# GpSimd scales all four heads' probabilities in a fused cross-attention and expert layer

**Trace summary.** How to read it: one execution, slowest core, us unless ns; L and a number is a source line. 1 busy time by engine, 2 the same in 40 slices (tenths; PEclk the granted TensorE clock), 3 DMA queues, 4 the chain that set the end, 5 groups by cost and what they waited for, 6 DMA issues and landing times.

```text
span 363.5 us, 6849 instructions
## 1 busy us (share of the span) xinstructions
PE 324.0 (89%) x2012; PEld 274.0 (75%) x2012; DVE 318.3 (88%) x696; ACT 243.9 (67%) x876; POOL 234.1 (64%) x344
## 2 busy tenths in 40 slices
PE   6668679989999989998999999998999899888895
PEld 5447567868887887787878878887878787777884
DVE  5699998999989998999999998999899989888822
ACT  3569777767776766677777776676767777666501
POOL 4868999767784778466774777467856675335100
PEclk9689999999999999999999999999999999999999
DMA  4831110001000010001000100001000000000000
GB/s 145 307 115 60 49 54 2 0 7 39 1 2 0 17 44 1 2 15 45 1 2 6 52 0 0 0 14 43 0 0 1 32 0 3 0 29 3 0 14 17
DMA packets 6795, 10.20 MB, mean 28 GB/s; under 512 B 1008, under 2 KB 5488, under 8 KB 6768
## 3 DMA queue, kind: packets, MB, share of 16 engines
q1 hardware_dynamic: 6768, 9.88, 8.4%
HBM read 8.83 MB, written 1.05 MB: 27 GB/s over the span
## 4 chain that ended last, share of the span: by engine, by line
DVE 38%; PE 37%; issue 13%; POOL 6%; ACT 4%; DMA 1%; DVEq 0%; POOLq 0%; SPq 0%; ACTq 0%
DVE probs L820 9%; DVE qprod L695 8%; PE ps_tr L951 6%; PE ps_pT L951 6%; PE ps_o L946 4%; DVE smax L782 3%; DVE pT_lo L665 3%; PE ps_o L948 3%; PE ps_o L947 3%; ACT pT_hi L505 2%; PE ps_s L946 2%; PE ps_q L946 2%; PE ps_q L948 2%; PE ps_s L947 2%; DVE w_lo L665 2%
## 5 line engine op out<-in xcount | busy, mean ns | idle before, releaser
L614 ACT ACTIVATE probs<-ps_s,sbias,qscale 128x256 f32<-128x256 f32 x128 | 70.9, 562 | 41.7 <-DVE sbias L789 41.7
L951 PE MATMUL ps_pT<-ident,probs 128*128 128x128 f32 x256 | 40.3, 280 | 19.9 <-DVE probs L820 18.4
L248 POOL TENSOR_TENSOR qrot<-qprod 128x256 f32<-128x256 f32 x31 | 22.9, 738 | 48.9 <-DVE qprod L695 48.9
L951 PEld LDWEIGHTS ps_pT<-ident,probs 128*128 128x128 f32 x256 | 28.4, 140 | 34.2 <-DVE probs L820 31.9
L434 POOL TENSOR_TENSOR probs<-probs,rsums 128x512 f32<-128x512 f32 x32 | 34.0, 1062 | 26.3 <-DVE rsums L900 26.3
L665 DVE TENSOR_TENSOR pT_lo<-ps_pT,pT_hi 128x512 fp32r<-128x512 f32 x64 | 43.3, 686 | 8.6 <-ACT pT_hi L505 8.5
L820 DVE TENSOR_SCALAR probs<-probs,rsums 128x256 f32<-128x256 f32 x64 | 48.0, 790 | 0.9
L505 ACT ACTIVATE pT_hi<-ps_pT 128x512 fp32r<-128x512 f32 x64 | 38.0, 593 | 13.5 <-PE ps_pT L951 13.1
L695 DVE TENSOR_TENSOR qprod<-ps_q,q_tab 128x512 f32<-128x512 f32 x64 | 41.0, 682 | 1.7 <-PE ps_q L948 0.4
L782 DVE TENSOR_REDUCE smax<-ps_s 128x2 f32<-128x512 f32 x64 | 41.0, 681 | 0.0
L946 PE MATMUL ps_s<-kT_lo,qT_hi 128*128 128x256 f32 x128 | 38.6, 302 | 0.6 <-DVE qT_lo L665 0.6
(11 more groups left out here) (169 smaller groups left out, 1017.7 us busy)
## 6 DMA issues: line engine op xcount, KB each, us to landing
w_raw<-in_weights SPq DMA_DIRECT2D x10, 512.0 KB, 4.8
x_ln<-in_x SPq DMA_DIRECT2D x8, 128.0 KB, 2.1
ctx_raw<-in_ctxT SPq DMA_DIRECT2D x8, 128.0 KB, 2.1
x_res<-in_x SPq DMA_DIRECT2D x8, 128.0 KB, 2.1
out<-later_tokens SPq DMA_DIRECT2D x8, 128.0 KB, 1.9
ffn_in_w<-in_experts_in SPq DMA_DIRECT2D x1, 136.0 KB, 6.5
norm_w<-in_norms SPq DMA_DIRECT2D x1, 128.0 KB, 6.6
up_w<-in_experts_out SPq DMA_DIRECT2D x1, 128.0 KB, 7.4
```

What stands on the lines that cost most here:

```text
L614: ins = a_.activation(probs[:, h, :], ps_s[h // 2][:, (h % 2) * KEYS:(h % 2 + 1) * KEYS], ACT.Exp, bias=sbias[:, h:h + 1], scale=qscale[:, ...
L951: return t_.matmul(out, src, ident[:, :], is_transpose=True, start=True, stop=True)
```

**Old kernel.**

| what | value |
|---|---|
| time, median of 3 runs | 369.32 us (365.84 to 369.38) |
| span of the profiled execution, first to last instruction | 363.5 us |
| TensorE busy | 324.0 us (89%) |
| VectorE busy | 318.3 us (88%) |
| ScalarE busy | 243.9 us (67%) |
| GpSimd busy | 234.1 us (64%) |
| mean granted TensorE clock | 0.986 of full speed |
| chain that ended last, by engine | VectorE 38%, TensorE 37%, issue 13%, GpSimd 6%, ScalarE 4% |

**Reference program.**

```python
q = rope(rms_norm(ln(x) @ Wq.T), pos)                 # 16 heads
k = rope(rms_norm(concat(ctx, ln(x)) @ Wk.T), pos2)   # 4 heads, 256 keys
v = concat(ctx, ln(x)) @ Wv.T
probs = softmax(q @ k.T / sqrt(128))                  # 128 x 256 for each head
x = x + (probs @ v) @ Wo.T
gate = softmax(ln(x) @ router.T), the two largest of 8 kept
x = x + sum over experts of gate * (silu(ln(x) @ down.T) @ up)
```

**Patch.** VectorE's two scaling instructions of the slot go away. GpSimd's `scale_probs` gets the pair of heads as an argument and is called twice in a slot: for the first pair ahead of `q_add` of the next group, for the second pair behind it, where it stood. Each pair has a semaphore, which `p_flip` waits for. Nothing else differs.

```diff
-            def scale_probs(g):
-                pool.wait_ge(s_rec[1], g + 1)
-                g_.tensor_tensor(probs[:, 2:4, :], probs[:, 2:4, :],
-                                 rsums[:, 2:4].unsqueeze(2).to_broadcast([P, 2, KEYS]), ALU.mult).then_inc(s_pn_pool, 1)
+            def scale_probs(g, j):
+                pool.wait_ge(s_rec[j], g + 1)
+                pair = slice(2 * j, 2 * j + 2)
+                g_.tensor_tensor(probs[:, pair, :], probs[:, pair, :],
+                                 rsums[:, pair].unsqueeze(2).to_broadcast([P, 2, KEYS]), ALU.mult).then_inc(s_pn[j], 1)
...
             def slot(g, n):
                 s, b, p = flags(n)
+                if n < GROUPS:
+                    scale_probs(g, 0)
                 if n + 1 < GROUPS:
                     q_add(g + 1)
                 if n < GROUPS:
-                    scale_probs(g)
+                    scale_probs(g, 1)
...
-                if n < GROUPS:
-                    dve.wait_ge(s_rec[0], g + 1)
-                    for h in range(2):
-                        ins = v_.tensor_scalar(probs[:, h, :], probs[:, h, :], rsums[:, h:h + 1], None, ALU.mult)
-                    ins.then_inc(s_pn_dve, 1)
...
-                pe.wait_ge((s_pn_dve, s_pn_pool)[j], g + 1)
+                pe.wait_ge(s_pn[j], g + 1)
```

More of the change, by code:

```diff
@@ L207, in xattn_ffn @@
         s_rec = [sem("sum_reciprocals0"), sem("sum_reciprocals1")]
-        s_pn_pool, s_pn_dve = sem("probs_scaled_pool"), sem("probs_scaled_dve")
+        s_pn = [sem("probs_scaled0"), sem("probs_scaled1")]
         s_pTps = [sem("pT_in_psum0"), sem("pT_in_psum1")]
```

**Predicted.** TensorE, almost without a gap and in fixed order, would wait at the queries' transposes for GpSimd's later adds: 369.3 us plus 10 us, less some 3 us given back by VectorE, gives 376 us, range 363 to 383.

**After the run.** The edit cost 2.0% of the run time.

| | time, median | against the kernel before, 95% interval |
|---|---|---|
| before | 367.58 us (365.31 to 369.38, 4 runs) | |
| after | 376.12 us (375.12 to 376.80, 4 runs) | 1.0203 [1.0135, 1.0272] |

The change makes the kernel about 2% slower; the medians differ by 8.5 us. The ratio and its interval come from the fast runs and are not the ratio of the two medians, which is 1.023. The profiled execution of after took 376.8 us, with a span of 375.1 us and a mean granted TensorE clock of 0.968; the span of the kernel before was 363.5 us, from an execution near the low end of its range.

What follows compares the result with a forecast made beforehand.

Steps and rivals of the forecast that it cites:

- the adds, and with them the queries' transposes, come 0.4 us later in three slots of four: In the slot's tail, GpSimd's new scaling delays its adds and `q_flip` about 0.4 us; none with gating; 24 x 0.4 = 10 us.
- The first pair's transposes came earlier: After the products and reciprocal, GpSimd's scaling would end about 216.3 us, so these transposes start some 0.4 us earlier.
- TensorE would wait there instead of for the probabilities: At `q_flip`, fixed order makes TensorE wait; output, second transposes and next products all come about 0.4 us later.
- a freer VectorE gives back 3 us at the start and where it queues: At the start and where VectorE queues, some 3 us returns against the 10 us of later adds.
- The time for the other side, 357 us: Next products start over 0.4 us earlier, adds' delay costs nothing, probabilities wait goes: 369.3 - 12.5; faster by over 1%: 0.22.
- the 12.5 us: TensorE's recurring wait for VectorE's scaled probabilities: 20 waits over about two thirds of the run.
- VectorE's 48 us: Scaling in the slot's tail: the change takes 48.0 us off VectorE, freeing it of 1.5 us a slot.

**Why the number was right, and one of its steps was not.**

The predicted time, 376 us, came out (376.12 us), and so did its direction. That the two agree to 0.1 us is luck: the forecast was 7 us on top of 369.3 us, and the rise was 8.5 us on top of 367.58 us, the median of before once a fourth run was in.

**The main cause of the measured outcome.** Two large costs nearly cancel. With the first pair of heads scaled on no engine the kernel takes 346.1 us. Scaling them on VectorE, as before, costs 20.6 us over that; scaling them on GpSimd ahead of its adds costs 30.0 us. The change takes off the first and puts on the second; the difference is 9.4 us and not the 8.5 us of the direct comparison, since the kernel before had a median of 366.68 us in one set of runs and 367.58 us in the other. What makes GpSimd's dear is its place: with as much work on GpSimd, but this scaling put behind that of the second pair and onto a spare tile, so that no transposes wait for it, the kernel took 351.7 us. So some 24 to 26 of the 30 us come from the scaling and the adds standing one behind the other between the products and TensorE's two groups of transposes, those of the first pair's probabilities and those of the queries. How much of it is the adds' delay and how much the first pair's wait, no run separates. Turning the two around doesn't help: with the adds first the kernel took 383.8 us.

**That the adds, and with them the queries' transposes, come 0.4 us later in three slots of four, and not at all in the fourth: right.** In the 16 middle slots (8 to 23) the stretch from the end of VectorE's products to the queries' transposes grew by 0.50, 0.37 and 0.35 us for s = 0, 1 and 2, and not at all in the slots with gating (s = 3). Over all 31 slots that transpose queries the differences add up to 10.6 us; the forecast had 10. The first pair's transposes came earlier, as forecast: 1.31 us behind the products in the slot with s = 2, against 1.77 us.

**That TensorE would wait there instead of for the probabilities: right.** Ahead of the queries' transposes it idled 22.8 us for GpSimd's adds, 2.3 us before. The wait for the first pair's probabilities, 6.1 us in the middle slots before, is gone there; outside them 10.8 us of waiting for probabilities, now GpSimd's, remain.

**That a freer VectorE gives back 3 us at the start and where it queues: this step failed in its place.** In the 16 middle slots the later transposes account for 4.8 us (the mean grew from 2.44 to 2.74 us), but that part of the run grew by only 1.6 us (158.24 to 159.81), so 3.2 us came back there. The amount is not firm: with the change in the loop only, slots 9 to 24, the transposes in them came 4.8 us later in sum too, and 1.6 us came back. Nor is all of it VectorE's shorter queue. Two tiny multiplications ahead of the exponentials, which VectorE makes beside GpSimd's work, took 7.45 us in these slots before and 6.27 us after, which is 1.2 of the 3.2 us; what the rest is, no run here shows. In the six slots behind, the transposes came 2.3 us later in sum, the stretch grew by 2.7 us, and nothing came back. At the start nothing came back that can be told: from the products of slot 0 to those of slot 8 alone two executions of the same instructions differ by 2.9 us (80.35 us before, 83.25 us with the change in the loop only).

**The time for the other side, 357 us, was set too high.** That was the case in which the later adds cost nothing and TensorE's wait for the probabilities goes; it took only the 12.5 us of that wait off. With as much work on GpSimd but nothing ahead of the adds the kernel took 351.7 us, and without the first pair's scaling 346.1 us. The 12.5 us covered two thirds of the run only and left out that the queries' transposes, which stand behind the wait in TensorE's order, come earlier too: without the first pair's scaling the stretch to them fell from 2.44 to 1.77 us, the slot from 9.89 to 9.15 us.

**What VectorE's 48 us were.** The prediction took 1.5 us a slot as VectorE's work. More than half of it was waiting for GpSimd. In the middle slots one of its scalings took 0.65 to 0.87 us, in every slot beside the adds; in the last slot, which has no adds, the two took 0.62 us together, which for 32 slots would be some 20 of the 48 us. And each of the 62 scalings of the other slots ended 0.15 us after the end of an instruction of GpSimd that ran beside it. The kernel before, line of the scaling (count, then ns minimum, median, maximum) from 110 to 330 us, and timelines of a slot with s = 2 and of the last slot:

```profile
L820 DVE TENSOR_SCALAR probs<-probs,rsums x44: 648/818/868, 116.3 to 323.6; 128x256 f32<-128x256 f32 x44
```

```profile
215.19 1.54 DVE L820 TENSOR_SCALAR probs<-probs,rsums 128x256 f32<-128x256 f32 x2
...
340.87 0.62 DVE L820 TENSOR_SCALAR probs<-probs,rsums 128x256 f32<-128x256 f32 x2
```

So the scaling on VectorE already ended just behind the adds (216.73 us to 216.58 us in the first of these slots): it ran beside them, but in their pace. It still cost 0.15 us behind the adds where GpSimd's costs 1.04 us ahead of them. The Trainium skill, "SBUF — State Buffer", section "SBUF: two separate sides", says that VectorE and GpSimd share a pair of ports: a GpSimd instruction, or a VectorE instruction in a two-port mode or with two inputs in SBUF, holds it from start to end, and the other engine is blocked meanwhile. The 0.15 us above agree with it; whether the scaling runs in such a mode, no run here shows. The Trainium skill, "GPSIMD Engine Reference", section "3. Performance versus the Vector engine", has a float32 addition with N = 2048 1.96 times slower on GpSimd than on VectorE. Here the same pair took 1.04 us as one multiplication on GpSimd and 0.62 us as two on VectorE undisturbed, a factor of 1.7.

**TensorE's clock is not the main cause.** After the change it fell to 1.2 GHz for some microseconds at four places in the first and last slots, each behind two or three waits of 0.8 to 1.3 us. With spare transposes in these gaps the granted clock of the profiled execution rose from 0.968 to 0.991, and the kernel stood at 1.0207 times the kernel before, against 1.0203 without them. At the same granted clock, 0.986 or more, before took 362.7 to 365.4 us and the kernel with spare transposes 372.9 to 374.7 us. The spare transposes cost something themselves, 2.8 us in four slots, so a share of up to about 3 us stays open. How the loss divides between the loop and the first and last slots is also open: with the change in the loop only the ratio was 1.0075, outside the loop only 1.0106, with intervals that overlap.

**What to carry to other kernels.**

Busy time says little about what an instruction is worth: ask what stands behind it in its engine's order, and what waits for that. Here work that ran beside another engine's in the same stretch cost less than half of its busy time, 20.6 of 48.0 us. Moved onto that engine, ahead of what is waited for, it cost nearly its whole length in every turn: 0.84 us a slot (9.99 against 9.15) of 1.04 us. What the freed engine gives back has to be measured; in the middle slots it was at most 3.2 of 4.8 us, and behind them nothing. To price such a move, run the kernel with the work left out: it gives both costs, and here it showed that a loss of 8.5 us was the difference between about 30 and 21 us.

**What the runs showed of the hardware.**

A tiny VectorE instruction can last until GpSimd's instruction beside it ends. The multiplications of two columns (128x2, both inputs in SBUF) take 0.27 us for two where nothing of GpSimd's stands in their way. In slot 2 GpSimd subtracts a weight tile for 2.40 us. Where it started first, the two multiplications took 1.74 and 1.96 us and ended 0.1 us behind it. Timelines of after, and of the kernel with the change in the loop only, which does in this slot just what the kernel before does:

```profile
56.72 2.40 POOL L375 TENSOR_TENSOR w_lo<-w_raw,w_hi 128x1024 fp32r<-128x1024 f32 x1
...
57.46 1.74 DVE L792 TENSOR_TENSOR sbias<-smax,qscale 128x2 f32<-128x2 f32 x2
```

```profile
55.39 2.40 POOL L378 TENSOR_TENSOR w_lo<-w_raw,w_hi 128x1024 fp32r<-128x1024 f32 x1
...
55.92 1.96 DVE L795 TENSOR_TENSOR sbias<-smax,qscale 128x2 f32<-128x2 f32 x2
```

In the trace of before the same two came first, and took their usual time:

```profile
55.84 0.27 DVE L789 TENSOR_TENSOR sbias<-smax,qscale 128x2 f32<-128x2 f32 x2
56.01 2.40 POOL L375 TENSOR_TENSOR w_lo<-w_raw,w_hi 128x1024 fp32r<-128x1024 f32 x1
```

Which of the two comes first is a matter of 0.2 us, and it moves the next products by 1.5 to 1.7 us. It is one candidate for the spread of the kernel before, 362.7 to 369.6 us over 13 runs; no run here tested that, and the granted clock differs between these runs too, from 0.979 to 0.991.
